# Turning the k features with small DMA block moves and VectorE's 32x32 transposition, instead of TensorE transposes

### Which function is being tuned?

```python
# x: (16, 512, 256); 16 heads of 16; per head 64 features of q and of k (R * M = 2 * 32)
qkv = x @ Wqkv + bqkv
feature(x) = exp(clip((x / |x|) @ omega * sqrt(2 s) - s, -20, 20)) / sqrt(M) * sqrt(weight)
# causal linear attention in chunks of 128 tokens:
ctx = sum over s <= t of (qf[t] . kf[s]) v[s];   den = sum over s <= t of (qf[t] . kf[s])
x = layernorm(x + (ctx / max(den, 1e-6)) @ Wout + bout)
h = relu(s0 * [x, -x] @ sign(k0)) * 2            # 512 -> 1024
h = relu(s1 * h @ sign(k1)) * 2                  # 1024 -> 1024
x = layernorm(x + s2 * h @ sign(k2))             # 1024 -> 256
```

### What was edited?

The eight TensorE transposes of each chunk and the two ScalarE copies of their banks go. In their place each of the three chunks takes 16 transfers from SBUF to SBUF, each of 32 partitions by 8 pairs by 32 floats (128 bytes each), which put the 32x32 blocks of the k features where they belong, and two transposes of VectorE (128x512, in 32x32 blocks) that turn each block in place. SyncE issues 32 of the 48 transfers of a sequence, ScalarE's queue 16. The feature tile is laid out by q or k, chunk and pair; both k groups are made ahead of both q groups. The scores wait for the groups they now need, and `add_state` waits for VectorE's turning. The mask output and the turned sums share the space of `xn` and `sq`, and the ring of four PSUM banks has 44 uses in a sequence instead of 50.

```diff
-GROUPS = ((0, 0), (0, 1), (1, 0), (1, 1))
+GROUPS = ((0, 1), (1, 1), (0, 0), (1, 0))
-USES = 50
+USES = 44
...
-        feat = sb("feat", [P, PAIRS, 2, T])
+        feat = sb("feat", [P, 2, TT, PAIRS, P])
+        k_blocks = sb("k_blocks", [P, TT - 1, PAIRS, 4, 2 * HD])
...
+        def move_k(eng, c, b):
+            for fb in range(4):
+                eng.dma_start(k_blocks[32 * b:32 * (b + 1), c, :, fb, :],
+                              feat[32 * fb:32 * (fb + 1), 1, c, :, 32 * b:32 * (b + 1)]).then_inc(k_moved[c], 16)
...
 # SyncE
+            def move(a):
+                for b in range(4):
+                    if b in BY_ACT:
+                        sp.wait_ge(feat_ready, a * 8 + (2 + b + 1))
+                    else:
+                        sp.wait_ge(feat_exp, a * (2 * PAIRS) + (4 + b + 1))
+                    move_k(sp, 0, b)
+                for c in (1, 2):
+                    for b in (0, 1):
+                        move_k(sp, c, b)
...
+            with sp.Fori(0, B - 4) as i:
+                store(i, i * 2 + 2)
+                load(i + 3, (i + 2) + 1)
+                move(i + 2)
+                sp.wait_ge(x_turned, (i + 1) * KT + KT)
+                load_blocks(i + 4)
...
 # ScalarE
+                act.wait_ge(feat_ready, a * 8 + 4)
+                act.wait_ge(feat_exp, a * 2 * PAIRS + 8)
+                move_k(act, 1, 2)
                 for c in range(TT):
-                    if a is not None and c < TT - 1:
-                        for half in range(2):
-                            n = use_kf(c, half)
-                            filled(act, n, a)
-                            act.activation(kf[:, c, 4 * half:4 * half + 4, :].rearrange("p g f -> p (g f)"),
-                                           ring[n % RING][:, :], ACT.Copy).then_inc(ring_drained[n % RING], 1)
                     if f is not None and c in (0, 2):
                         hidden(6 + c // 2, f)
+                    if c == 0:
+                        move_k(act, 1, 3)
...  # the copies of the state
+                    if c == 0:
+                        move_k(act, 2, 2)
+                        move_k(act, 2, 3)
...
 # VectorE
+            def turn_k(c, a):
+                dve.wait_ge(k_moved[c], a * 256 + 256)
+                for half in range(2):
+                    nc.vector.transpose(
+                        kf[:, c, 4 * half:4 * half + 4, :].rearrange("p g f -> p (g f)"),
+                        k_blocks[:, c, 4 * half:4 * half + 4, :, :].rearrange("p g f i -> p (g f i)")
+                        ).then_inc(kf_made, 1)
...
                     for half in range(2):
                         mask(0, half, a)
+                    turn_k(0, a)
...
                                 mask(c + 1, 0, a)
                                 mask(c + 1, 1, a)
+                                if c < TT - 2:
+                                    turn_k(c + 1, a)
                                 divide(c, a, steps)
...
 # TensorE
-            def turn_kf(c, a):
-                for half in range(2):
-                    n = use_kf(c, half)
-                    bank_free(n, a)
-                    for j in range(4):
-                        ins = turn(ring[n % RING][:, j * P:(j + 1) * P], feat[:, 4 * half + j, 1, c * P:(c + 1) * P],
-                                   ident[:, :])
-                    ins.then_inc(ring_filled[n % RING], 1)
...
             def add_state(c, a):
-                for half in range(2):
-                    taken(use_kf(c, half), a)
+                pe.wait_ge(kf_made, a * (TT - 1) * 2 + 2 * (c + 1))
```

More of the change, by code:

```diff
@@ L72, in use_score @@
 def use_score(c, half, odd):
-    return [(24, 26), (30, 32), (36, 38), (43, 45)][c][half] + odd
-def use_kf(c, half):
-    return (28, 34, 41)[c] + half
+    return (24, 28, 32, 37)[c] + 2 * half + odd
 def use_proj(c):
-    return (40, 47, 48, 49)[c]
-GROUPS = ((0, 0), (0, 1), (1, 0), (1, 1))
+    return (36, 41, 42, 43)[c]
+GROUPS = ((0, 1), (1, 1), (0, 0), (1, 0))
 BY_ACT, BY_DVE = (0, 1), (2, 3)
-USES = 50
+USES = 44
 def turns(bank):
@@ L191, in build @@
         xnb = sb("xnb", [P, TT, 2 * EMBED])
-        feat = sb("feat", [P, PAIRS, 2, T])
+        feat = sb("feat", [P, 2, TT, PAIRS, P])
+        k_blocks = sb("k_blocks", [P, TT - 1, PAIRS, 4, 2 * HD])
         kf = sb("kf", [P, TT - 1, PAIRS, P])
         state = sb("state", [P, PAIRS, 2, 2 * HD])
-        probs = sb("probs", [P, 4, 4, P])
-        o_turned = sb("o_turned", [P, 2 * (2 * P + HD)])
+        probs = xn[:, :, :].rearrange("p t (j n) -> p t j n", j=4)
+        o_turned = sq[:, :, :].rearrange("p a c -> p (a c)")[:, 0:2 * (2 * P + HD)]
         den = sb("den", [P, 2 * 4, 2])
@@ L268, in build @@
         feat_clipped = sem("feat_clipped")
+        k_moved = [sem(f"k_moved{i}") for i in range(TT - 1)]
+        kf_made = sem("kf_made")
         o_filled = sem("o_filled")
@@ L326, in features @@
             half, w = GROUPS[g]
-            return feat[:, 4 * half:4 * half + 4, w, :].rearrange("p j (t b i) -> p b j t i", b=4, i=2 * HD)[:, b]
+            return feat[:, w, :, 4 * half:4 * half + 4, 2 * HD * b:2 * HD * (b + 1)].rearrange("p t j i -> p j t i")
+        def move_k(eng, c, b):
+            for fb in range(4):
+                eng.dma_start(k_blocks[32 * b:32 * (b + 1), c, :, fb, :],
+                              feat[32 * fb:32 * (fb + 1), 1, c, :, 32 * b:32 * (b + 1)]).then_inc(k_moved[c], 16)
         def projected(g, b):
@@ L380, in _ @@
             load(1, 1)
+            move(0)
             load_blocks(2)
             sp.wait_ge(xt_filled, KT + KT)
[L383 to L386, removed]
-                store(i, i * 2 + 2)
+            load(2, 2)
+            move(1)
+            sp.wait_ge(x_turned, KT)
+            load_blocks(3)
+            with sp.Fori(0, B - 4) as i:
+                store(i, i * 2 + 2)
+                load(i + 3, (i + 2) + 1)
+                move(i + 2)
+                sp.wait_ge(x_turned, (i + 1) * KT + KT)
+                load_blocks(i + 4)
+            store(B - 4, (B - 4) * 2 + 2)
             load(B - 1, B - 1)
-            for seq in (B - 3, B - 2):
-                store(seq, seq * 2 + 2)
+            move(B - 2)
+            store(B - 3, (B - 3) * 2 + 2)
+            move(B - 1)
+            store(B - 2, (B - 2) * 2 + 2)
             for part in range(2):
@@ L1181, in scores @@
             def scores(c, half, a):
-                tok = slice(c * P, (c + 1) * P)
                 for j in range(4):
@@ L1187, in scores @@
                         if j == 0:
-                            pe.wait_ge(feat_ready, a * 8 + 4 * half + 4)
-                            pe.wait_ge(feat_exp, a * 2 * PAIRS + 8 * half + 8)
+                            pe.wait_ge(feat_ready, a * 8 + 2 * half + 6)
+                            pe.wait_ge(feat_exp, a * 2 * PAIRS + 4 * half + 12)
                     for odd in range(2):
@@ L1194, in scores @@
                         part = slice(FD * odd, FD * (odd + 1))
-                        ins = mm(ring[n % RING][:, j * P:(j + 1) * P], feat[part, p, 1, tok], feat[part, p, 0, tok],
+                        ins = mm(ring[n % RING][:, j * P:(j + 1) * P], feat[part, 1, c, p, :], feat[part, 0, c, p, :],
                                  start=True, stop=True)
@@ L1229, in causal_sum @@
                             ins = mm(o_ps[32 * j:32 * j + 32, 2 * odd + half, :], state[:, p, odd, :],
-                                     feat[:, p, 0, c * P:(c + 1) * P], start=False, stop=True)
+                                     feat[:, 0, c, p, :], start=False, stop=True)
                 if half:
@@ L1293, in sequence @@
                 for c in range(TT):
-                    if a is not None:
-                        if c < TT - 1:
-                            turn_kf(c, a)
                     if f is not None:
```

### What does the profiler show before the change?

One profiled execution on the slowest core, in us unless ns is written; L12 is line 12 of the kernel. 1 busy time (PEld: TensorE's weight loads), 2 busy tenths in 40 slices (PEclk: granted clock), 3 DMA queues, 4 the chain that ended last, 5 costly groups with the idle time before them and its releaser, 6 DMA issues.

```text
span 1372.9 us, 36139 instructions
## 1 busy us (share of the span) xinstructions
PE 1337.6 (97%) x14256; PEld 886.6 (65%) x14256; DVE 1004.7 (73%) x2292; ACT 595.2 (43%) x1033; POOL 280.1 (20%) x526
## 2 busy tenths in 40 slices
PE   4899999999999999999999999999999999999987
PEld 3746758566575765757567585765757567585677
DVE  5876777767777687776767768687776767767674
ACT  2856261452615436262352615436163362615531
POOL 3040040502305031040501305031050401305010
PEclk8899999999999999999999999999999999999999
DMA  4101020010201002020020201002020020100000
GB/s 124 32 3 30 2 48 2 17 33 2 47 3 41 8 2 47 2 47 2 1 48 2 47 2 39 10 2 47 2 47 2 1 48 2 32 2 16 2 1 32
DMA packets 82636, 30.15 MB, mean 22 GB/s; under 512 B 63800, under 2 KB 82104, under 8 KB 82488
## 3 DMA queue, kind: packets, MB, share of 16 engines
q1 hardware_dynamic: 82488, 27.80, 8.7%
HBM read 19.40 MB, written 8.39 MB: 20 GB/s over the span
## 4 chain that ended last, share of the span: by engine, by line
PE 95%; DVE 2%; ACT 1%; issue 0%; DMA 0%; SPq 0%; DVEq 0%; ACTq 0%
PE fring L1147 31%; PE ring L1105 12%; PE ring L1195 9%; PE fring L1159 7%; PE ring L1176 5%; PE o_ps L1224 5%; PE ring L1252 5%; PE fring L1131 4%; PE s_ps L1242 4%; PE ring L1205 4%; PE o_ps L1229 3%; PE ring L1370 2%; PE o_ps L1131 2%; PE s_ps L1131 2%; PE fring L1115 1%; PE ring L1382 1%
## 5 line engine op out<-in xcount | busy, mean ns | idle before, releaser
L1147 PE MATMUL fring<-h,w 128*128 128x512 f16 x1920 | 434.6, 379 | 0.0
L1147 PEld LDWEIGHTS fring<-h,w 128*128 128x128 f16 x1920 | 183.1, 98 | 209.4
L814 DVE TENSOR_TENSOR probs<-ring,causal 128x512 f32<-128x512 f32 x256 | 159.2, 683 | 86.5 <-PE ring L1195 86.5
L432 POOL TENSOR_TENSOR rn_t<-rn 128x64 f32<-128x64 f32 x93 | 27.2, 292 | 954.8 <-DVE ssq L776 950.0
L1105 PE MATMUL ring<-wqkv_sb,xT 128*128 128x512 f32 (+1 forms) x512 | 175.1, 492 | 5.1 <-DVE xres L848 2.0
L739 DVE SCALAR_TENSOR_TENSOR h<-fring,h 128x512 f16<-128x512 f32 x180 | 122.7, 688 | 69.8 <-ACT h L489 68.9
L489 ACT ACTIVATE h<-fring 128x512 f16<-128x512 f32 x180 | 106.8, 593 | 135.0 <-PE fring L1147 118.8
L945 DVE TENSOR_SCALAR feat<-ring,cst 128x512 f32<-128x512 f32 x128 | 97.8, 806 | 66.6 <-PE ring L1176 66.6
L1105 PEld LDWEIGHTS ring<-wqkv_sb,xT 128*128 128x128 f32 x512 | 94.2, 191 | 77.1 <-issue 66.8
L513 ACT ACTIVATE xln<-xres,rs 128x256 f32<-128x256 f32 x64 | 33.3, 590 | 253.5 <-DVE rs L895 253.5
L1195 PE MATMUL ring<-feat 64*128 64x128 f32 x2048 | 132.6, 279 | 1.3 <-DVE feat L954 1.3
(11 more groups left out here) (145 smaller groups left out, 1840.0 us busy)
## 6 DMA issues: line engine op xcount, KB each, us to landing
x_land<-in_x SPq DMA_DIRECT2D x16, 512.0 KB, 5.6
out<-y SPq DMA_DIRECT2D x15, 512.0 KB, 4.9
x_blocks<-in_x SPq DMA_DIRECT2D x112, 64.0 KB, 3.3
h<-in_k SPq DMA_DIRECT2D x1, 1024.0 KB, 7.2
wqkv_sb<-in_Wqkv SPq DMA_DIRECT2D x1, 768.0 KB, 4.4
h<-in_k SPq DMA_DIRECT2D x1, 512.0 KB, 6.9
out<-y SPq DMA_DIRECT2D x2, 256.0 KB, 2.2
bqkv_sb<-in_bqkv SPq DMA_DIRECT2D x1, 384.0 KB, 5.0
```

The source lines that it names most:

```text
L814: tt(probs[:, 2 * half + odd, :, :], ring[n % RING][:, :].rearrange("p (h t) -> p h t", h=4), causal[:, :].unsqueeze(1).to_broadcast([P, 4 ...
L1147: ins = mm(fring[n % F_RING][:, :], w1[:, k, m * P:(m + 1) * P], h0[:, k, part, :], start=(k + part == 0), stop=(k == HT - 1 and part == 1))
```

### How long did it take before?

| | before |
|---|---|
| measured time | 1375.02 us |
| profiled execution, its own time | 1374.67 us |
| span of the profile | 1372.9 us |
| PE busy | 1337.6 us (97%) |
| PEld (weight load, overlaps PE) | 886.6 us (65%) |
| DVE busy | 1004.7 us (73%) |
| ACT busy | 595.2 us (43%) |
| POOL busy | 280.1 us (20%) |
| chain that ended last | PE 95%, DVE 2%, ACT 1% |
| DMA queue q1 | 82488 packets, 27.80 MB, 8.7% of 16 engines |

### What did the forecast say?

The prediction took TensorE, busy 97% of the span, to bound the kernel: 1375 us, minus 50 for the removed transposes, plus 6 of waits, gave 1331 us, range 1320 to 1354 us.

### Did it help?

The kernel now needs 2.8% less time.

The changed kernel takes 1337.14 us (median of 4 runs, 1334.74 to 1338.34) against 1374.8 us for the kernel before (median of 4): a ratio of 0.9724, 95% interval 0.9707 to 0.9741, faster by 37.7 us. The forecast was 1331 us with a range of 1320 to 1354 us.

The account below looks back on a forecast made before the run.

Parts of the forecast that it names:

- What the transposes are worth: On TensorE, each chunk's eight transposes delay the next matmul by 1.04 us; removing them from 48 chunks saves 50 us.
- VectorE not bound on the whole, tight in places: VectorE, given 96 transposes, is busy about 1070 us of about 1330, 80%; masks leave almost nothing before the sums.
- 0.4 us of waits on each sequence, 6 us: Waits allowed because VectorE is locally tight; its first-chunk work takes about 6.6 us against 5.9 us of TensorE.
- The first chunk's blocks in time: First chunk's 16 transfers: issues take 7.1 us, a landing 3.3 us; they should land before VectorE's turning.
- The step called the weakest: Second chunk's block transfers, issued by ScalarE, land with about 1 us to spare.
- The way to the other side: Late packets delay VectorE's turning, masks and hidden tiles; 2 us a chunk gives about 1421 us; slower overall: chance 0.10.

### Why was the prediction right, and where it was 6 us short?

**The main cause.** The kernel got 37.7 us faster because 384 transposes left TensorE, which is busy 97% of the time and sets the pace. With the transposes taken away and nothing put in their place the kernel took 1326.4 us, 48.9 us less than before; with the new order of the groups, the new layout and the shared buffers but the transposes still on TensorE it took 1374.8 us, as before. About 11 us of the 49 were given back, two thirds of them in one place, the first sequence. Of the 6 us between the forecast (1331 us) and the measured 1337.1 us, 1 us is the transposes' (48.9 instead of 50) and 5 us are waits.

**What the transposes are worth: right.** The prediction took 1.04 us for each group of eight from its place in the timeline (the next matmul began at 711.98 instead of 710.94) and made 50 us of 48 such groups. Measured: 48.9 us, 1.02 us a group. The sum of busy time (55.0 us for the transposes) would have promised more, since neighbours overlap: a group of eight lasts 1.21 us in that timeline and delays the next matmul by 1.04 us. The mean hides a spread: three groups are worth 2.9 us in a pass of the loop, 4.7 us in the first sequence.

**VectorE not bound on the whole, tight in places: right for the loop.** It forecast 1070 us busy, 80%; it is 1057 us, 79%. Its turnings cost TensorE 0.12 us in a pass of the loop (80.01 against 79.89 us with them left out).

**The term that was mis-sized: "0.4 us of waits on each sequence, 6 us".** By the median times it is 10.7 us (1337.1 against 1326.4 us with moves and turnings left out). The profiled executions, which lie 12.4 us apart, show where: 0.26 us in each of 14 passes (80.15 against 79.89 us), which is 3.7 us and less than forecast, but 8.1 us in the first sequence alone (43.7 us from the turning of the second sequence's input on TensorE to the first turning of layer-normed rows, 35.6 us with moves and turnings left out). There the change loses more than the transposes gave: the stretch took 40.3 us before. The prediction read its slack from the middle of the run, where half an MLP tile (1.9 us of matmuls) lies in every chunk, and multiplied by 16. In the first sequence there is no MLP, and every new step stands on the chain:

- VectorE's turnings cost 3.0 us there (38.6 us with that sequence's moves left out, 35.6 us with the turnings gone too). With the moves left out VectorE is busy 15.59 of the first 16.62 us, and TensorE waits for its masks, up to 1.6 us at once. A part may be the clock: TensorE's granted clock rose from 0.50 to 1.00 about 3.1 us into the stretch in the profile with the turnings and 1.9 us into it in the one without, which by my estimate (1.2 us at half the clock) is worth up to 0.6 us.
- The block moves cost 5.1 us: leaving them out in that sequence alone brought the stretch from 43.7 to 38.6 us and the kernel from 1337.1 to 1332.5 us, the same time as with no moves in any sequence (1332.2 us).

The chain that ended last, in the first sequence of the kernel after (start us, us, what; L334 issues the block moves, SPq and ACTq are the queues of SyncE and ScalarE, kf is what VectorE has turned):

```profile
49.33 0.65 SPq L334
...
50.02 3.66 DMA k_blocks<-feat
53.70 1.32 DVE kf L844 x2
55.06 1.15 PE s_ps L1276 x32
...
56.61 0.22 ACTq L334
56.83 0.18 ACT state L624
57.01 0.60 ACTq L334
...
59.02 1.45 ACTq L334
...
62.12 0.64 ACTq L334
...
64.35 2.36 ACT w L554 x2
66.73 0.38 ACT state L624
67.13 0.39 ACT state L624
67.56 0.65 PE o_ps L1259 x8
```

It runs through SyncE's issues and the landing of the first chunk's last block (53.68 us) to the turning, and then through ScalarE: its issues reach from 57.01 to 62.8 us, the preparation of the MLP weights stands behind them, and only then comes the copy of the state, for which TensorE waits 3.6 us. With ScalarE's 16 issues left out in that sequence alone the wait for the state was gone and the stretch took 40.6 us, 3.1 us less; the wait for the first turning stayed, at 2.3 us. This split rests on one profile of each kernel: the times (1335.94 us, runs from 1333.9 to 1337.22, against 1334.74 to 1338.34) overlap.

**The first chunk's blocks in time: only just.** The prediction put the 16 issues at 0.443 us each, 7.1 us, from transfers of twice the size, and a landing at 3.3 us, and with features ready 10 us and masks some 3 us more ahead it left 2.6 us to spare. An issue here takes 0.612 us (median) and 16 in a row take 10.6 us. The landing was sized about right where it counts: the median transfer needs 2.0 us, but the first chunk's last one 3.51 us in one pass in the middle of the run and 3.66 us in the first sequence. So the spare time is nearly gone: in that pass the first 16 issues begin at 676.52 us, the last block lands at 689.98 us, and the turning starts at 690.26 us. VectorE waited for blocks 10 times, 5.6 us in all, 2.5 us of it in the first sequence.

**The step called the weakest, ScalarE's transfers for the second chunk: held.** They were to land with about 1 us to spare. In the same pass the last one lands at 694.57 us, 1.7 us before VectorE turns that chunk (696.26 us), and no wait of VectorE for blocks is at a second chunk. What ScalarE's transfers cost was its time for issuing them, which the prediction put at nothing: in the first sequence the copy of the state stood behind them.

The Trainium skill's page "DMA: Bandwidth & Descriptors", section "Issuing engines are not separate DMA queues", says that issuing from several engines saves only the time the sequencer takes to start a transfer, usually small beside the transfer itself. Here it isn't small: 0.612 us beside a landing of 2.0 us.

**The way to the other side didn't come.** Late packets holding VectorE back by 2 us a chunk would have given 1421 us. Taking away all the block moves (12288 packets of 128 bytes in each sequence) shortened a pass by 0.14 us.

### What carries over to other kernels?

A transposition on a saturated TensorE is worth what the timeline shows between its neighbours, and here it could go to VectorE and small transfers for almost nothing (0.26 us a pass) wherever other work covered them. Price such a change by stretch, not by multiplying one pass: the first sequence without cover gave back 8 us, over twice what the 14 passes gave back together. Count the issues as work of the engine that makes them, about 0.6 to 0.75 us each here, and put none on an engine's queue ahead of a copy that TensorE waits for.

### What did the runs show of the hardware?

- A transfer of 32 KB in 256 pieces of 128 bytes held the queue for 0.612 us on SyncE and 0.634 us on ScalarE, while one of 64 KB in 512 pieces of 128 bytes, from the input in HBM, held SyncE's queue for 0.443 us in the kernel before and 0.349 us in the kernel after (medians all). SyncE's 32 issues took 22.46 us in the first sequence without ScalarE's issues beside them and 23.32 us with them, so the cost is hardly one of sharing.
- The median of the time from issue to landing hides what a chain waits for. It is 2.0 us for the 32 KB transfers, but the 16th that SyncE issues in a sequence, the one the first turning needs, took 3.4 to 4.2 us in 11 of the 16 sequences and 2.1 to 2.2 us in the other five. Why isn't shown.
- TensorE's clock fell in the first sequence of the kernel after. The granted clock by stretch (us, busy time of PE, PEld, DVE, ACT, POOL, then PEclk, DMA share, GB/s):

```profile
60.00:67.50 7.50, 3.91 (x76) 3.02 (x67) 7.36 (x15) 4.25 (x5) 0.00 (x0) 1.00 0.59 86
67.50:71.30 3.80, 3.74 (x52) 3.14 (x56) 1.72 (x3) 3.51 (x4) 0.00 (x0) 0.55 0.35 56
71.30:88.20 16.90, 15.87 (x181) 11.13 (x182) 13.88 (x43) 10.59 (x14) 0.00 (x0) 1.00 0.00 1
```

  After a stretch in which TensorE was busy 3.91 of 7.50 us and stood waiting for the last 3.6 of them, the granted clock is 0.55, near the lower of its two levels (1.2 and 2.4 GHz). With ScalarE's issues left out in that sequence it was 1.00 from 62 to 74 us. The 32 small matmuls and 16 scores from 67.56 to 71.28 us took 3.7 us; the same work took 2.1 us in the kernel before (63.14 to 65.25 us). So by this comparison the late copy cost TensorE 1.6 us beyond the wait itself. The Trainium skill's page "TensorE: Matmul & The Clock Gate", section "What's actually happening", says that the throttled state is the default and activity releases it; the trace agrees, with 0.55 behind the half-idle stretch and 1.00 again from 71.30 us.
